# A Mamba and expert stage: next batch prepared a round ahead, PSUM operands for convolution and routing, state sums on PE

### What is the reference?

```python
h = tok(x, weight, weighted_sum)                 # einsum bhid,oi,od->bho
h = h + mamba(layernorm(h))                      # d_inner 512, 16 states, 4 taps
h = h + moe(layernorm(h))                        # 16 experts, top 4 in 2 of 4 groups, plus a shared expert
h = h + attention(layernorm(h))
h = h + modulated_ffn(layernorm(h))

def mamba(x):
    x_in, z = split(x @ W_in)
    u = silu(conv1d(x_in, conv_w) + conv_b)      # causal, per channel
    dt, Bm, Cm = split(u @ W_xproj)
    delta = softplus(dt @ W_dt + b_dt)
    dA = exp(delta * A);  dBu = (delta * u) * Bm
    for t in tokens:                             # a scan over the tokens, for every channel and state
        h = dA[t] * h + dBu[t];  y[t] = sum_over_states(h * Cm[t])
    return ((y + D_skip * u) * silu(z)) @ W_out
```

### What does the change do?

- The preparation of batch b+1 (`prep`) is spread over steps 0 to 14 of round b, and now includes `u`, `zg`, `delta` and the store of the B and C rows. `u`, `zg` and `delta` have two buffers; `du` of the first half is made at step 18 of the round before, that of the second half at step 3.
- The end of a round (skip, gate, projection's residual) and the last expert block run inside the first steps of the next round.
- Convolution taps read `x` straight from the PSUM bank of the input projection, one chunk at a time; the copies `xpad` and `z_raw` are gone. The tanh of `u` goes to PSUM, that of `z` reads and the gate multiplies from PSUM.
- Routing keeps a copy of one operand of each comparison in PSUM bank 5 and ranks the experts one token tile (256 elements) at a time instead of two.
- All 16 states of a half are summed by PE (`ON_VECTOR = ()`).
- The expert blocks start at step 14 instead of step 12, and some steps have two (`moe_at`). The rounds are unrolled in place of a hardware loop.

```diff
-SUMMED = 12
+ON_VECTOR = ()
...
+    PREP_END = 15
+    TURN_AT = 16
+
+    moe_at = [14 + (9 * j) // 10 for j in range(MOE)] + [KSTEP, KSTEP + 1]
+    paired = [j for j in range(MOE) if moe_at[j + 1] == moe_at[j]]
...
@@ VectorE: preparation
+                def conv(c):
                     for j in range(1, TAPS):
...
+                        V.scalar_tensor_tensor(u[:, q, c, j:S], ps[:, 6 + c % 2, 0:S - j], taps[:, c, tap:tap + 1],
+                                               u[:, q, c, j:S], ALU.mult, ALU.add).then_inc(prep_vector.sem, 1)
...
+                def u_gate(c):
+                    after_scalar(f"thu{c}")
+                    V.scalar_tensor_tensor(u[:, q, c, :], ps[:, 6 + c % 2, :], 1.0, u[:, q, c, :], ALU.add, ALU.mult)\
+                        .then_inc(prep_vector.sem, 1)
+
+                def z_gate(c):
+                    after_scalar(f"thz{c}")
+                    V.scalar_tensor_tensor(zg[:, q, c, :], zg[:, q, c, :], 1.0, ps[:, 4, :], ALU.add, ALU.mult)\
+                        .then_inc(prep_vector.sem, 1)
...
@@ VectorE: ranking of the experts
+                for t in range(4):
+                    if k == (11, 11, 12, 12)[t]:
...
+                        V.tensor_tensor(cg, other, own, ALU.is_gt).then_inc(route_vector.sem, 1)
+                        step(V.tensor_tensor(ce, other, own, ALU.is_equal), f"ceq{t}")
+                        step(V.tensor_tensor(ce, ce, lower[:], ALU.mult), f"ceql{t}")
+                        step(V.tensor_tensor(c_gt, c_gt, c_eq, ALU.add), f"csum{t}")
+                        step(V.tensor_reduce(rank[:, t * E:(t + 1) * E], cg, AX.X, ALU.add), f"cr{t}")
...
@@ VectorE: the round
+            for r in range(B):
+                for k in range(KSTEP):
+                    scan(r, k, 0)
+                    early = [j for j in range(MOE) if r and j not in paired and moe_at[j] + 1 == k]
+                    for j in early:
+                        expert_act(r - 1, j)
...
+                    scan(r, k, 1)
+                    for j in early:
+                        expert_weigh(r - 1, j)
...
+                    if k == 3:
+                        input_scale(r, 1)
+                    if r + 1 < B:
+                        prep(r + 1, k)
+                    if r:
+                        route(r - 1, k)
+                        for j in paired:
+                            if moe_at[j] == k:
+                                expert_act(r - 1, j)
+                                expert_weigh(r - 1, j)
...
+                    if k == NS:
+                        scan_end(r, 0)
+                    if k == NS + 2 and r + 1 < B:
+                        input_scale(r + 1, 0)
@@ TensorE: the round
+            for r in range(B):
...
+                for k in range(KSTEP + 1):
+                    if k and k - 1 not in ON_VECTOR:
+                        sum_states(r, k - 1)
+                    if r:
+                        route(r - 1, k)
+                        for j in range(MOE + 1):
+                            if moe_at[j] == k:
+                                expert_step(r - 1, j)
+                    if r + 1 < B:
+                        prep(r + 1, k)
```

More of the change, by code:

```diff
@@ L128, in mamba_and_experts @@
     lower = sb("lower", [P, E, E])
[L130 to L134, removed]
+    u = sb("u", [P, 2, DC, S])
+    zg = sb("zg", [P, 2, DC, S])
+    delta = sb("delta", [P, 2, DC, S])
     du = sb("du", [P, DC, S])
     mx = sb("mx", [P, HC, S])
+    xc = sb("xc", [P, HC, S])
+    xd = sb("xd", [XD, S])
     comb_t = sb("comb_t", [P, S], BF16)
@@ L176, in mamba_and_experts @@
     g_gt = view(1136, 4, NG * NG)
[L177 to L190, removed]
+    grank = view(1200, 4 * NG)
+    masked = view(1216, 4 * E)
+    rank = view(1280, 4 * E)
+    wsum = view(1344, 4)
+    c_eq = ps[:, 5, 0:E * E]
+    s_ps = ps[:, 5, 256:256 + 4 * E]
+    gsum_ps = ps[:, 5, 320:320 + 4 * NG]
+    g_eq = ps[:, 5, 336:336 + 4 * NG * NG].rearrange("p (t n) -> p t n", t=4)
+    masked_ps = ps[:, 5, 400:400 + 4 * E]
+    wsum_ps = ps[:, 5, 0:4]
+    comb_ps = ps[:, 5, 64:64 + 4 * E].rearrange("p (t e) -> p t e", t=4)
+    left_ps = ps[:, 5, 128:128 + 4 * E].rearrange("p (t e) -> p t e", t=4)
+    ws_t = u[:, 0, 0:1, :].rearrange("p a (c o) -> p (a c) o", c=HC)
+    v_rep = u[:, 0, 1:3, :].rearrange("p a (c o) -> p (a c) o", c=2)
+    tok_loaded, loaded, experts_loaded, down_loaded, xd_stored = (
+        sem(n) for n in ("tok_loaded", "loaded", "experts_loaded", "down_loaded", "xd_stored"))
     x_loaded = [sem(f"x_loaded_{n}") for n in ("lo", "hi")]
+    b_loaded, c_loaded = ([sem(f"{n}_loaded{i}") for i in range(2)] for n in ("b", "c"))
     setup_vector = Steps(sem("setup_vector"), [f"tok{k}" for k in range(XC)]
@@ L209, in mamba_and_experts @@
-    scan_scalar = Steps(sem("scan_scalar"), [f"dA{k}_{i}" for k in range(KSTEP) for i in range(2)])
[L210 to L215, removed]
+    prep_tensor = Steps(sem("prep_tensor"), ["tok_lo", "tok", "mean", "var", "inv", "x0", "x1", "z0", "x2", "x3", "z1", "z2",
+                                             "xd", "z3", "dt2", "dt3", "dt0", "dt1"])
@@ new lines, in mamba_and_experts @@
+    du_vector = Steps(sem("du_vector"), ["du0", "du1"])
+    scan_scalar = Steps(sem("scan_scalar"), [f"dA{k}_{i}" for k in range(KSTEP) for i in range(2)])
+    scan_vector = Steps(sem("scan_vector"), [f"scan{k}_{i}" for k in range(KSTEP) for i in range(2)])
+    input_pool = Steps(sem("input_pool"), [f"dBu{k}" for k in range(KSTEP)])
+    output_pool = Steps(sem("output_pool"), [f"hC{k}" for k in range(KSTEP)])
+    sum_tensor = Steps(sem("sum_tensor"), [f"Y{k}" for k in range(KSTEP) if k not in ON_VECTOR])
@@ L246, in load_x @@
             def load_x(b, hi):
[L248 to L254, removed]
+                if hi and b:
+                    sp.wait_ge(prep_tensor.sem, prep_tensor.at(b, "tok_lo"))
+                elif b:
+                    sp.wait_ge(prep_tensor.sem, prep_tensor.at(b - 1, "tok"))
+                dst = x_first_hi if hi and b == 0 else x_in[:]
+                sp.dma_start(dst, a["x"][b][:, hi * half:(hi + 1) * half, :]).then_inc(x_loaded[hi], 16)
             for dst, src in (
@@ L294, in rnd @@
[L294 to L320, removed]
+                sp.dma_start(c_row[:, k % 2, :], bc_dram[r % 2, row:row + 1, :].to_broadcast([P, S])).then_inc(c_loaded[k % 2], 16)
@@ new lines, in _ @@
+            store_rows(0)
+            for r in range(B):
+                for k in range(KSTEP):
+                    load_b(r, k)
+                    if k:
+                        load_c(r, k - 1)
+                    elif r:
+                        load_c(r - 1, KSTEP - 1)
+                    if k == 4 and r + 1 < B:
+                        load_x(r + 1, 1)
+                    if k == 8 and r + 2 < B:
+                        load_x(r + 2, 0)
+                    if k == 8 and r + 2 == B:
+                        sp.wait_ge(prep_tensor.sem, prep_tensor.at(B - 1, "tok"))
+                        for dst, name in ((qkv_w, "qkv_w"), (o_w, "o_w")):
+                            sp.dma_start(dst, a[name].rearrange("(c p) o -> p c o", p=P)).then_inc(proj_loaded, 16)
+                    if k == 17 and r + 1 < B:
+                        store_rows(r + 1)
@@ L355, in _ @@
-            with pool.Fori(0, B) as b:
-                rnd(b)
+                        input_part(r, k + 1)
+                    elif r + 1 < B:
+                        input_part(r + 1, 0)
+                    output_part(r, k)
         @block.scalar
@@ L446, in expert_step @@
                 A.activation(m_act[:, j % 2, :], ps[:, 4, :], ACT.Tanh, scale=0.5).then_inc(expert_scalar.sem, 1)
-            def rnd(b, before, after):
-                entry(b)
-                scan_step(b, 0)
-                for k in range(KSTEP + 1):
-                    if k + 1 < KSTEP:
-                        scan_step(b, k + 1)
-                    if before:
-                        route(b - 1, k)
-                        if 0 <= k - 1 - MOE_AT < MOE:
-                            expert_step(b - 1, k - 1 - MOE_AT)
-                    if after:
-                        front(b + 1, k)
             act.wait_ge(tok_loaded, TOK_LOADS)
-            for k in range(8):
-                front(0, k)
+            for k in range(6):
+                prep(0, k)
             act.wait_ge(loaded, LOADS)
@@ L468, in _ @@
             act.wait_ge(setup_vector.sem, setup_vector.at(0, "pad"))
-            for k in range(8, KSTEP):
-                front(0, k)
-            rnd(0, False, True)
-            with act.Fori(1, B - 1) as b:
-                rnd(b, True, True)
-            rnd(B - 1, True, False)
-            for k in range(MOE_AT):
+            for k in range(6, PREP_END):
+                prep(0, k)
+            decay(0, 0)
+            for r in range(B):
+                for k in range(KSTEP):
+                    if k + 1 < KSTEP:
+                        decay(r, k + 1)
```

(176 more changed lines are left out.)

608 lines of the change are left out of this document (291 added, 317 removed).

### What did one profiled run look like?

One profiled execution on the slowest core, in us unless ns is written; L12 is line 12 of the kernel. 1 busy time (PEld: TensorE's weight loads), 2 busy tenths in 40 slices (PEclk: granted clock), 3 DMA queues, 4 the chain that ended last, 5 costly groups with the idle time before them and its releaser, 6 DMA issues. The chain is left out here.

```text
span 2831.9 us, 19963 instructions
## 1 busy us (share of the span) xinstructions
PE 2306.9 (81%) x5348; PEld 1005.8 (36%) x5348; DVE 1953.4 (69%) x1855; ACT 812.7 (29%) x1138; POOL 1267.4 (45%) x544
## 2 busy tenths in 40 slices
PE   6756878768878877886887786597899999798999
PEld 2312423323333333332334332143344444343443
DVE  2586888697798778769778886974445999753000
ACT  2433423432432243243334224231142000120121
POOL 0795865667476476756647665680000000320000
PEclk8876889899888978998998896697999999999999
DMA  4432321222232132222222222220100000448231
GB/s 159 127 104 75 102 72 57 94 85 78 68 93 74 48 117 74 74 75 89 74 59 91 74 74 75 70 93 0 38 0 0 0 0 0 175 164 318 77 109 52
DMA packets 104291, 227.24 MB, mean 80 GB/s; under 512 B 14416, under 2 KB 25480, under 8 KB 97312
## 3 DMA queue, kind: packets, MB, share of 16 engines
q1 hardware_dynamic: 99376, 200.30, 22.5%
q10 hardware_dynamic: 2304, 16.78, 1.5%
q0 software_dynamic: 2544, 9.44, 0.9%
HBM read 201.83 MB, written 24.64 MB: 80 GB/s over the span
## 5 line engine op out<-in xcount | busy, mean ns | idle before, releaser
L345 POOL TENSOR_TENSOR scan_region<-scan_region,c_row 128x1024 f32<-128x1024 f32 x256 | 611.1, 2387 | 408.9 <-DVE scan_region L740 407.0
L339 POOL TENSOR_TENSOR scan_region<-du,b_row 128x1024 f32<-128x1024 f32 x256 | 624.2, 2440 | 263.3 <-DVE du L733 263.0
L740 DVE TENSOR_TENSOR_SCAN scan_region<-ps,scan_region 128x512 f32<-128x512 f32 x512 | 595.7, 1205 | 78.4 <-POOL scan_region L339 65.8
L426 ACT ACTIVATE ps<-delta,a_neg 128x512 f32<-128x512 f32 x512 | 351.5, 690 | 910.5 <-DVE scan_region L740 908.5
L486 PE MATMUL ps<-scan_region,ident 128*128 128x512 f32 x768 | 439.2, 703 | 134.0 <-POOL scan_region L345 122.0
L486 PE MATMUL ps<-mx,up_w 128*128 128x512 f32 x512 | 268.5, 650 | 92.5 <-DVE m_act L770 92.4
L486 PEld LDWEIGHTS ps<-scan_region,ident 128*128 128x128 f32 x768 | 163.4, 223 | 365.7 <-POOL scan_region L345 171.8
L770 DVE SCALAR_TENSOR_TENSOR m_act<-m_act,ps 128x512 f32<-128x512 f32 x160 | 109.7, 686 | 202.4 <-ACT m_act L446 201.4
L486 PE MATMUL ps<-m_act,down_w 128*128 128x512 f32 x512 | 245.2, 602 | 2.2 <-DVE m_act L775 2.2
L1444 POOL MEMSET base_f<- 128x128 f32 x1 | 0.2, 204 | 523.5 <-POOLq L981 523.5
L486 PEld LDWEIGHTS ps<-mx,up_w 128*128 128x128 f32 x512 | 97.1, 199 | 242.6 <-DVE m_act L770 155.2
(11 more groups left out here) (200 smaller groups left out, 3013.8 us busy)
## 6 DMA issues: line engine op xcount, KB each, us to landing
b_row<-bc_dram SPq DMA_DIRECT2D x256, 256.0 KB, 3.1
c_row<-bc_dram SPq DMA_DIRECT2D x256, 256.0 KB, 3.1
tw<-in_tw_dram SPq DMA_DIRECT2D x16, 1024.0 KB, 11.7
own_w<-mixed ACTq DMA_DIRECT2D x16, 1024.0 KB, 8.0
tw<-own_w SPq DMA_DIRECT2D x16, 1024.0 KB, 7.5
x_in<-in_x_dram SPq DMA_DIRECT2D x15, 1024.0 KB, 5.3
out_dram<-x_in POOLq DMA_DIRECT2D x8, 512.0 KB, 7.5
part_w<-base_part POOLq DMA_DIRECT2D x6, 512.0 KB, 6.8
```

Source lines behind the costliest of these rows:

```text
L339: nc.gpsimd.tensor_tensor(h[:, k % TILES], du[:, 2 * half:2 * half + 2, :], spread_over(b_row[:, k % 2, :], 2), ALU.mult)\
L345: nc.gpsimd.tensor_tensor(h[:, k % TILES], h[:, k % TILES], spread_over(c_row[:, k % 2, :], 2), ALU.mult)\
L426: A.activation(ps[:, 2 + i, :], delta[:, c, :], ACT.Exp, scale=a_neg[:, c, n:n + 1]).then_inc(scan_scalar.sem, 1)
L740: V.tensor_tensor_scan(v, ps[:, 2 + i, :], v, 0.0, ALU.mult, ALU.add).then_inc(scan_vector.sem, 1)
```

### How fast was the old version?

| | before |
|---|---|
| median time | 2824.0 us (three runs, 2821.39 to 2830.84) |
| profiled execution's own time | 2833.76 us |
| its span | 2831.9 us |
| PE busy | 2306.9 us (81%) |
| PE weight loads busy | 1005.8 us (36%) |
| DVE busy | 1953.4 us (69%) |
| ACT busy | 812.7 us (29%) |
| POOL busy | 1267.4 us (45%) |
| granted TensorE clock, mean | 0.895 |

### What was predicted before the run?

PE was to bound each full round: 183 + 17 = 200 us, 182 at the better clock, plus perhaps 20 of waits, expected 207. Seven rounds' 224 us and the first's 25 off gave 2575 us, range 2490 to 2670.

### What happened to the run time?

The edit saved 5.0% of the run time.

The changed kernel took 2682.3 us (median of four runs, 2679.33 to 2683.39) beside 2822.69 us for the kernel before on the same chip: ratio 0.9496, 95% interval 0.9475 to 0.9517. The forecast was 2575 us, so the gain is 140 us where 249 were expected.

A forecast was written before the change was run, and what follows sets the result against it.

The forecast's parts named there:

- The sums on PE: Mamba stage: sums over the states leave DVE, 9 us a round less, and add 17 us a round to PE.
- DVE would fall from 197 to about 155 us a round: Mamba rounds: without the state sums and with PSUM operands, DVE needs about 155 us a round instead of 197.
- A convolution piece would take perhaps half: Convolution on DVE: 1691 ns a piece falls perhaps to half with one operand in PSUM, 11 us a round.
- The gap before `du`: Between two rounds: POOL's idle time before the input products, 28 us a round, is removed by preparing the next batch earlier.
- PE's waits in its order: PE, working in order, waits at preparation chains, the experts' start and shared PSUM banks: perhaps 20 us a round.
- PE becomes the limit of the whole round: Full Mamba rounds: PE, at 183 + 17 = 200 us a round at granted clock 0.88, becomes the limit.
- the clock's credit: PE's 200 us a round at clock 0.88 would be 182 at 0.97, the clock where PE was 93% busy.
- PE's work before: PE's busy time in the kernel before, scaled from a window to one Mamba round: 183 us.
- The count of rounds: Mamba stage: seven full rounds gain 32 us each, 224 us, and the first round, without experts, some 25 us.

### Why the forecast of 2575 us missed and the kernel still gained 140 us

**The main cause of the gain is that the convolution and the routing read one operand from PSUM, which keeps these DVE instructions from waiting for POOL in the first half of a round.** With the operands of both taken back to SBUF, and the pipelining and the sums kept as changed, the kernel took 2800.2 us: 118 of the 140 us were gone. The convolution's operand alone, with the copy that it saves ACT, was worth 69 us (2751.3 us without it), the routing's 58 (2739.9 us). In the kernel before, a convolution piece took 1691 ns in the mean and a comparison of the routing 2831 ns; after, 746 ns and, for half the elements, 423 ns. The time counts although DVE is idle a third of the round after the change (144.6 us busy of 221.9): in steps 7 to 15, DVE's next scan stands behind these instructions in its order, POOL's product waits for the scan, PE's state sum waits for POOL, and the next matmuls of the preparation, which feed DVE again, stand behind that sum. What the PSUM operands would give in the kernel before, without the other parts, was not run.

**The work across the boundary of two rounds has a share too.** With the end of a round put back ahead of the next round's first scan, the kernel took 2727.2 us, 45 us more. Before, POOL was busy 5.47 us in the last 36.5 us of a round, which held the entry of the next batch; that stretch is gone. The preparation made a round ahead was not undone alone, so its own share is read from the traces only. These parts are not independent (118 and 45 are more than 140). With the PSUM operands left out, pipelining and sums together are worth 0.85% against the kernel before (0.55 to 1.14%).

**The sums on PE gave nothing.** The forecast counted 9 us a round off DVE and 17 us onto PE. With the last four states of each half summed by DVE again, the kernel took 2682.9 us against 2682.3. In a round of 221.8 us (221.9 in the changed kernel) PE had 15.2 us less and DVE 9.6 more. Those steps lie where PE waits anyway or works off a backlog, so what one engine gave, idle time took.

**The steps of the forecast that held.** DVE would fall from 197 to about 155 us a round: it came to 144.6. A convolution piece would take perhaps half: 1691 to 746 ns. The gap before `du` would go: POOL waits for other things 3.8 us a round there instead of 28.6 for `du`. The sums would add 17 us to PE: they were 15.2. PE's waits in its order would be about 20 us: they were 23.8.

**The step that failed in the mechanism is that PE becomes the limit of the whole round.** It is the limit in steps 16 to 31 (88.9 us busy of 89.3) and nearly in steps 0 to 6 (54.1 of 57.8). In steps 7 to 15 the limit is the ring of waits through the four engines: with 15 us less on PE, the last four states of each half being summed by DVE, the round did not get shorter, and with two convolution taps left out, which changes nothing in PE's work, the kernel took 2647.0 us, 35 us less.

**The term that failed most in the sum is the clock's credit.** The forecast had 200 us of PE work a round at a granted clock of 0.88, and made it 182, since in another stage, where PE was 93% busy, the clock was 0.97. So it took 18 us off and put 20 us of waits on. The mean over the round rose only to 0.91, and about 7 us came back: PE's 190.3 us before and the 15.2 us of the sums would be 205.5, and a full round of the changed kernel has 198.1. In the kernel with the last four states summed by DVE, the 444 records of the kernel before took 182.9 us in rounds at a clock of 0.91, and 187.5 us in rounds at 0.89. The clock was 1.00 in steps 16 to 31, but 0.87 in steps 7 to 12 and 0.59 in steps 13 to 15, where PE stands idle again and again. In the trace of the changed kernel a state sum's four matmul records take 3.78 us behind an idle wait of 3.07 us in step 13, the first four of the shared expert again 3.75 us behind 3.74 us, and four such records 1.88 us later in step 15:

```profile
978.90 3.43 PE L476 MATMUL ps<-gate_w,mx 128*128 128x16 f32 x16
982.17 2.06 PE L476 MATMUL ps<-ident,inv 128*128 128x128 f32 x8
984.02 3.62 PE L476 MATMUL ps<-h,ident 128*128 128x512 f32 x4
...
1040.14 3.78 PE L476 MATMUL ps<-h,ident 128*128 128x512 f32 x4 [3.07 <-POOL h L327]
1047.66 3.75 PE L476 MATMUL ps<-mx,sup_w 128*128 128x512 f32 x4 [3.74 <-DVE delta L755]
1052.89 3.74 PE L476 MATMUL ps<-mx,sup_w 128*128 128x512 f32 x4 [1.48 <-DVE m_act L795]
1056.47 1.88 PE L476 MATMUL ps<-h,ident 128*128 128x512 f32 x4
```

The waits and the clock go together there, and the forecast took one as a cost and the other as a gain. The Trainium skill (TensorE: Matmul & The Clock Gate, Part 1) says that an idle array falls back to half its clock and comes back only after sustained work; the trace agrees behind those waits, with 3.75 us and 1.88 us for the same four records. At the end of step 6 a state sum took 3.62 us too, right behind 24 records of 16 and 128 columns (the first three rows); PE's last idle wait there was 1.70 us long and had ended 7.4 us earlier. Which of the two lowered the clock at that place, no run here separates.

**A second term was too small: PE's work before.** The 183 us a round were scaled from one window of 250 us. Rounds 1 to 6 of that trace have 190.3 us of PE each. So it is luck that the sum without the clock's credit, 183 + 17 + 20 = 220, comes near the measured 221.7: the 7 us that the first term lacked and the 7 us that the clock did give back cancel. And 182 + 20 is 202, while 207 was forecast; the 5 us between have no term. From the runs the sum is 190.3 + 15.2 - 7.4 + 23.8 = 221.9, where 7.4 is what lies between 205.5 and 198.1.

**The count of rounds was too large.** The forecast took 32 us from each of seven rounds and 25 us from the first. Only six rounds have both experts and preparation beside the scan, and they gave 20.0 us each; the last gave 12.5 and the first 10.6. With the count put right, even 32 us a full round would have given 34 us less than forecast (six times 32, and 12.5 and 10.6, are 215 against 249).

### What carries over to other kernels?

Where VectorE and GpSimd work side by side, put one tensor input of VectorE's two-input instructions into PSUM if a bank is free; here it was worth more than the rearranged end of a round (118 us against 45). Judge a freed engine by the stretch in which its instructions stand between others' waits, not by its share of a round. And don't count idle time and a better clock for TensorE at once: read the granted clock of the stretches where the waits will be, and take an engine's work from whole rounds and not from one window.

### What did the runs show of the hardware?

One instruction of DVE, 128 partitions by 509 to 511 elements with two tensor inputs in SBUF, in the kernel with the operands back in SBUF (durations ns min/median/max), first over the span, then in the first 85 us, where POOL does nothing but start a transfer:

```profile
L709 DVE SCALAR_TENSOR_TENSOR u<-m_act,taps,u x96: 724/751/2722, 48.8 to 1555.9; 128x511 f32<-128x511 f32 x32, 128x510 f32<-128x510 f32 x32, 128x509 f32<-128x509 f32 x32
```

```profile
L709 DVE SCALAR_TENSOR_TENSOR u<-m_act,taps,u x12: 745/750/752, 48.8 to 64.9; 128x511 f32<-128x511 f32 x4, 128x510 f32<-128x510 f32 x4, 128x509 f32<-128x509 f32 x4
```

Alone it takes 750 ns, and about half of them do so in the rounds too (the median of all is 751); the others take up to 2722 ns, about 1970 ns more, which is within one POOL product of 2350 ns. A slow one ends about 0.5 us behind the end of the POOL product that it met: one of 2718 ns from 136.99 us on ended at 139.71, the product at 139.16. So the cost is a wait behind one POOL instruction and not a slower rate, and its mean (1440 ns in two rounds) depends on how often the two meet. It can be more than one: in the kernel before, with the same taps on SBUF operands, a single one took 7474 ns, beside three POOL products back to back.

```profile
L703 DVE SCALAR_TENSOR_TENSOR u_raw<-front_region,taps,u_raw x96: 723/752/7474, 52.2 to 1677.9; 128x512 f32<-128x512 f32 x96
```

The Trainium skill (SBUF — State Buffer, "Who interferes with whom") says that a DVE instruction with two SBUF inputs contends with a GpSimd instruction that reads SBUF, and that one with at most one SBUF input does not; the trace agrees, with 2722 ns at most against 751 ns at most for all 96 taps with one input in PSUM. The same for small routing instructions: with two inputs of 64 elements in SBUF one took 2389 ns in this kernel and the next of its shape 226 ns, while both took 232 to 233 ns with one input in PSUM.

Unexpected was how far the wait reaches: with 16.3 us more of DVE (and four copies of ACT) the round was 13.6 us longer, though DVE was idle for 75 us of it. POOL pays too: its product took 2.77 to 2.79 us where it met the taps, and 2.35 us beside those with an input in PSUM.
